# The decays' rows of fourteen scan units: a broadcast transfer from DRAM in place of transpositions on TensorE

**Profile.** One profiled execution on the slowest core, in us unless ns is written; L12 is line 12 of the kernel. 1 busy time (PEld: TensorE's weight loads), 2 busy tenths in 40 slices (PEclk: granted clock), 3 DMA queues, 4 the chain that ended last, 5 costly groups with the idle time before them and its releaser, 6 DMA issues. The chain is left out here.

```text
span 676.5 us, 15941 instructions
## 1 busy us (share of the span) xinstructions
PE 619.1 (92%) x6020; PEld 500.9 (74%) x6020; DVE 428.9 (63%) x1159; ACT 329.5 (49%) x794; POOL 276.9 (41%) x298
## 2 busy tenths in 40 slices
PE   4997999999999999999999999776999999999854
PEld 2546997469999548999845988664788888878744
DVE  6279950664432275443059867659688888899963
ACT  3563334754343664444575352144776966844320
POOL 3000288501011001011044463456485685886883
PEclk9899999999999999999999999966999999999987
DMA  8930241205677003675013010021512201000111
GB/s 262 302 91 1 59 164 44 70 1 148 199 217 221 1 1 93 215 208 160 13 32 122 18 33 16 2 59 47 158 30 82 80 23 38 17 13 2 36 43 48
DMA packets 49035, 57.04 MB, mean 84 GB/s; under 512 B 5824, under 2 KB 38592, under 8 KB 48960
## 3 DMA queue, kind: packets, MB, share of 16 engines
q1 hardware_dynamic: 45888, 49.73, 24.6%
q0 software_dynamic: 3072, 6.30, 3.1%
HBM read 41.26 MB, written 14.75 MB: 83 GB/s over the span
## 5 line engine op out<-in xcount | busy, mean ns | idle before, releaser
L1026 POOL TENSOR_TENSOR og_g<-o_g,gate 128x512 f32<-128x512 f32 x32 | 40.7, 1272 | 256.2 <-DVE o_g L1209 143.3
L894 ACT ACTIVATE hT<-bank,we 128x128 f32<-128x128 f32 x156 | 45.1, 386 | 77.5 <-PE bank L765 77.5
L656 PE MATMUL bank<-xT,wqkv 128*128 128x512 f32 x128 | 62.7, 613 | 0.0
L1314 DVE TENSOR_SCALAR ebuf<-ebuf 128x512 f32<-128x512 f32 x64 | 28.2, 441 | 53.5 <-ACT ebuf L954 53.5
L1224 DVE TENSOR_TENSOR obuf<-bank,we 128x128 f32<-128x128 f32 x39 | 11.2, 287 | 72.3 <-PE bank L775 72.3
L1178 DVE TENSOR_TENSOR sm<-bank,causal 128x512 f32<-128x512 f32 x64 | 41.1, 683 | 17.7 <-PE bank L674 17.7
L954 ACT ACTIVATE ebuf<-bank 128x512 f32<-128x512 f32 x64 | 38.0, 598 | 25.6 <-PE bank L656 22.2
L985 POOL DMA_INDIRECT xn<-eo_sorted,posi x32 | 31.9, 997 | 30.3 <-DMA eo_sorted<-obuf 21.4
L775 PE MATMUL bank<-we,hT 128*128 128x128 f32 x312 | 43.3, 282 | 0.0
L765 PE MATMUL bank<-xTr_all,we 128*128 128x128 f32 x312 | 41.2, 275 | 0.0
L656 PEld LDWEIGHTS bank<-xT,wqkv 128*128 128x128 f32 x128 | 23.2, 193 | 23.3 <-issue 22.6
(11 more groups left out here) (322 smaller groups left out, 1551.3 us busy)
## 6 DMA issues: line engine op xcount, KB each, us to landing
we<-in_we SPq DMA_DIRECT2D x39, 578.0 KB, 4.0
w<-in_we SPq DMA_DIRECT2D x19, 258.0 KB, 3.1
xs_sorted<-zero_t SPq DMA_DIRECT2D x1, 4096.0 KB, 27.1
xs_sorted<-zero_t SPq DMA_DIRECT2D x1, 2496.0 KB, 13.6
eo_sorted<-obuf SPq DMA_DIRECT2D x39, 64.0 KB, 3.8
xTr_all<-xs_sorted SPq DMA_DIRECT2D x9, 256.0 KB, 3.9
wqkv<-in_w_qkv SPq DMA_DIRECT2D x2, 768.0 KB, 8.4
xr<-xs_sorted SPq DMA_DIRECT2D x19, 64.0 KB, 1.8
```

Source lines behind the costliest of these rows:

```text
L656: filled0(pe.matmul(o[:, :], wqkv[:, c:c + P], xT[:, g, :], start=True, stop=True), "qk", g, j)
L894: m = act.activation(hT[:, t % 2, i, :], psum0("eh", t)[:, i * P:(i + 1) * P], ACT.Gelu, bias=bias[:, i:i + 1])
L1026: pool.tensor_tensor(og_g[:, :, :], o_g[:, :, :], gate[:, :, p * P:(p + 1) * P], ALU.mult).then_inc(og_ready, 1)
```

**Starting point.**

| | before |
|---|---|
| time, median of 3 runs | 679.42 us |
| profiled execution, its own time | 678.28 us |
| its span in the profile | 676.5 us |
| PE (TensorE matmul) busy | 619.1 us, 92% |
| DVE (VectorE) busy | 428.9 us, 63% |
| ACT (ScalarE) busy | 329.5 us, 49% |
| POOL (GpSimd) busy | 276.9 us, 41% |
| granted TensorE clock, mean | 0.966 |

**Computes.**

```
xn  = layernorm(x)
s   = mamba2(xn, forward) + flip(mamba2(flip(xn), backward))
x   = x + s * silu(moe(xn))

mamba2: z, xBC, dt = split(x @ in_w.T);  dt = softplus(dt + dt_bias)
        xh, Bm, Cm = split(silu(causal_conv4(xBC)))
        dA = exp(dt * A)                                  # one decay per token and head
        S  = S * dA_t + dt_t * x_t (outer) B_t            # over the tokens
        y  = S C_t + Dp * xh;  y = rmsnorm(y * silu(z)) * norm_w;  return y @ out_w.T
```

**Modification.** Units 0 and 1 keep the transpositions. For units 2 to 15 the decays come from DRAM. Once, TensorE transposes all 128 columns of decays (2 directions x 2 sequences x 8 chunks x 4 heads) in one go, ScalarE copies them out of PSUM and stores them as 128 rows to DRAM. For each of these units ScalarE's queue issues a transfer that reads the unit's rows (2 sequences x 2 KB) and writes them to all 128 partitions of Lm, two units ahead. VectorE's scan then reads Lm and writes Lm in place, with the addend as before. The 28 L jobs of these units leave the list of PSUM jobs and one (decayT) joins it, so that the jobs behind them fall on other banks.

```diff
-    names = conv_names(0) + [("z", 0), ...] + unit_names(0) + conv_names(1)
+    names = conv_names(0) + [("z", 0), ...] + unit_names(0) + conv_names(1) + [("decayT",)]
...
-            names += [("z", u + 1), ("L", u + 1, 0), ("L", u + 1, 1)]
+            names += [("z", u + 1)]
+        if u == 0:
+            names += [("L", 1, 0), ("L", 1, 1)]
...
+            decayT = s1("decayT", P, P)
+            decay_d = nc.dram_tensor("decay_rows", (P, P), F32, kind="Internal").ap()
+            decay_rows = decay_d.rearrange("(d b c h) t -> d c b (h t)", d=2, b=B, c=NT)
...
@@ TensorE, step(u)
                             z_job(u + 1)
-                            L_jobs(u + 1)
+                        if u == 0:
+                            L_jobs(1)
...
                     conv_jobs(1)
+                    o = open1(pe, "decayT")
+                    filled1(pe.transpose(o[:, 0:P], flat_dt(dAz_all), ident[:, :]), "decayT")
...
@@ ScalarE
+                    def load_decays(u):
+                        d, c = UNITS[u]
+                        if u == 2:
+                            act.wait_ge(decay_stored, 16)
+                        act.wait_ge(xE_ready, u - 1)
+                        for b in range(B):
+                            done1(act, "G", u - 2, b)
+                        act.dma_start(Lm[:, u % 2, :, :, :].rearrange("p b h t -> p b (h t)"),
+                                      decay_rows[d, c].partition_broadcast(P)).then_inc(decay_loaded[u % 2], 16)
...
                             z_silu(u + 1)
+                        if u + 2 < NU:
+                            load_decays(u + 2)
...
                     tokens(0)
+                    full1(act, "decayT")
+                    taken1(act.activation(decayT[:, :], psum1("decayT")[:, 0:P], ACT.Copy), "decayT")
+                    done1(act, "decayT")
+                    act.dma_start(decay_d, decayT[:, :]).then_inc(decay_stored, 16)
...
@@ GpSimd, scale_x(u), before xE
-                        for b in range(B):
-                            done1(pool, "L", u, b)
+                        if u >= 2:
+                            pool.wait_ge(scanned, B * (u - 1))
+                        else:
+                            for b in range(B):
+                                done1(pool, "L", u, b)
...
@@ VectorE, scans(u); weights(u) waits for `scanned` in the same way
+                        if u >= 2:
+                            dve.wait_ge(decay_loaded[k], 16 * (u // 2))
                         for b in range(B):
-                            full1(dve, "L", u, b)
-                            if b == 0 and u >= 2:
-                                dve.wait_ge(xE_ready, u - 1)
-                            taken1(dve.tensor_tensor_scan(Lm[:, k, b, :, :]..., psum1("L", u, b)[:, :],
-                                                          ident4..., 0.0, ALU.mult, ALU.add), "L", u, b)
+                            row = Lm[:, k, b, :, :]
+                            if u >= 2:
+                                dve.tensor_tensor_scan(flat(row), flat(row), flat(ident4[:, :, :]), 0.0, ALU.mult, ALU.add
+                                                       ).then_inc(scanned, 1)
+                            else:
+                                full1(dve, "L", u, b)
+                                taken1(dve.tensor_tensor_scan(flat(row), psum1("L", u, b)[:, :], flat(ident4[:, :, :]), 0.0,
+                                                              ALU.mult, ALU.add), "L", u, b)
```

More of the change, by code:

```diff
@@ L234, in mamba_jobs @@
 def mamba_jobs():
-    names = conv_names(0) + [("z", 0), ("sums",), ("pos1",), ("L", 0, 0), ("L", 0, 1)] + unit_names(0) + conv_names(1)
+    names = conv_names(0) + [("z", 0), ("sums",), ("pos1",), ("L", 0, 0), ("L", 0, 1)] + unit_names(0) + conv_names(1) + [("decayT",)]
     for u in range(NU):
@@ L1442, in build @@
             skip_ready, xb_ready = sem("skip_ready"), sem("xb_ready")
+            decayT_ready, decay_stored, scanned = sem("decayT_ready"), sem("decay_stored"), sem("scanned")
+            decay_loaded = [sem(f"decay_loaded{z}") for z in range(2)]
             root1_ready, yh_ready, scaled_ready = sem("root1_ready"), sem("yh_ready"), sem("scaled_ready")
@@ L2111, in scans @@
                         k = u % 2
+                        flat = lambda t: t.rearrange("s h t -> s (h t)")
+                        if u >= 2:
+                            dve.wait_ge(decay_loaded[k], 16 * (u // 2))
                         for b in range(B):
-                            full1(dve, "L", u, b)
-                            if b == 0 and u >= 2:
-                                dve.wait_ge(xE_ready, u - 1)
-                            taken1(dve.tensor_tensor_scan(Lm[:, k, b, :, :].rearrange("s h t -> s (h t)"), psum1("L", u, b)[:, :],
-                                                          ident4[:, :, :].rearrange("s h t -> s (h t)"), 0.0, ALU.mult, ALU.add),
-                                   "L", u, b)
+                            row = Lm[:, k, b, :, :]
[6 more added lines that the diff above has]
+                                                              ALU.mult, ALU.add), "L", u, b)
                     def weights(u):
@@ L2122, in weights @@
                         for b in range(B):
-                            done1(dve, "L", u, b)
+                            if u >= 2:
+                                dve.wait_ge(scanned, B * (u - 2) + b + 1)
+                            else:
+                                done1(dve, "L", u, b)
                             full1(dve, "G", u, b)
```

**After the run.** Run time went up by 1.3%.

The change made the kernel slower: 688.39 us (median of 4 runs, 687.54 to 688.82) against 680.2 us for the kernel before (4 runs, 678.75 to 681.07). The ratio is 1.0131, with a 95% interval from 1.0111 to 1.0150. That is 8 to 9 us lost.

A forecast was written before the change was run, and what follows sets the result against it. The prediction took TensorE to bound the kernel before 632 us, with VectorE close behind, then VectorE and GpSimd. It summed 679.4 - 11 + 5 + 1 = 674.4 us and predicted 674.5 us, range 667.5 to 682.0.

The forecast's parts named there:

- The transfers are issued two units ahead and should be hidden: Decay transfers for 14 units: issued two units ahead, so expected to be hidden.
- the transfers' issue and the new order of banks: Cost allowed for issuing the transfers and for the changed order of PSUM banks: 1 us together.
- TensorE sets the pace, 0.95 us a unit: Stretches of expert and output products: TensorE leads, and each unit with experts saves 0.95 us without its transpositions.
- the saving: Time gained by removing the transpositions of 14 units: a ceiling of about 11 us.
- the scan's operand: Scans reading two SBUF tensors wait for GpSimd: 0.5 us a unit over 14 units, 5 us taken as lost on VectorE.
- the units with experts: Nine units with expert products: 8.5 us saved at full yield.
- The part on the units with output products: Three units with output products: VectorE's 9.53 us allow at most 0.77 us each, 2.3 us saved.
- The tail behind GpSimd's first gather: Units after 632 us, where VectorE and GpSimd lead: removing transpositions gives back nothing.

**Why the prediction was wrong.**

**The measured outcome and its main cause.** The kernel went from 680.2 to 688.39 us, mainly because the first transfer of decays was issued at 476 us among the loads of the experts' first weights. These then landed after up to 6.4 us (3.4 before), TensorE stood still for 3.7 us and then ran about 4 us on the lower level of its clock. With that one transfer left out the changed kernel took 681.9 us, with it issued some microseconds later 682.8 us.

**"The transfers are issued two units ahead and should be hidden" failed.** Thirteen of them were: without any transfer the kernel took 681.7 us, as without the first alone. I took an early issue for a free one, and asked only whether the data come in time for their own reader. Over the 7 us around TensorE's wait (477 to 484 us) the DMA engines were 73% busy without this transfer and 96% with it. The prediction had 1 us for the transfers' issue and the new order of banks together, and nothing for what a transfer does to other loads; it was 6.5 us.

**"TensorE sets the pace, 0.95 us a unit" failed as badly.** Without any transfer the changed kernel is still 1.1 us slower than the one before (681.7 us, against 680.6 us for the latter measured beside it), where the saving and the scan's operand together were to give about 6 us. I had counted 8.5 us for the units with experts. From the scan of unit 2 to that of unit 10 the kernel before takes 100.8 us, and the changed kernel 100.8 as well. That is not the operand's doing alone: with the scan left as it was and 6.9 us of the 14.7 us of transpositions taken away, the kernel took 678.8 us, 1.8 us less, and this stretch 100.1. With the change only for the even units from 4 on, where no scan got longer in this stretch, it took 100.0 us. What all of it would give with the scan left as it was no run measured.

A busy share of 98% had hidden a loop over several engines. In the kernel before ScalarE handed over xs (the convolved x of the next unit) just in time: the transpose of x started at 525.09 us, 0.43 us after xs was done at 524.66. In the changed kernel xs was done at 531.55 and the transpose started at 531.60, after a wait. ScalarE makes xs in a fixed order behind the experts' last steps, which wait for GpSimd, and before that for TensorE's own experts' products. A microsecond of TensorE's work removed ahead of that hand-over mostly became waiting. From 487 us to the first gather TensorE's idle time for ScalarE's xs and x1T (the experts' input) went from nothing to 6.4 us. With the scan left as it was the waiting was instead for VectorE's convolution, 1.8 us where it was 0.2. I also cut the pair at 24.0 us, by the clock and not from mark to mark; it is 25.5 us.

**The part on the units with output products was right in kind, and too high.** I counted three units at 0.77 us, 2.3 us. From the scan of unit 11 to that of unit 14 the kernel before takes 29.8 us and the changed one 28.6, 1.3 us less: two of the three units went from 10.3 to 9.3 us, and the other, with 9.3 us before, took 9.9. The tail behind GpSimd's first gather takes 47 us with either kernel, as foreseen.

**The scan's operand was named, but not its road.** I put 5 us on VectorE. (The working, 0.5 us for each of 14 units, is 7 us and not the "about 6" from which I came to 5.) Scans got longer in five units only, by 1.0 us a unit in four of them and 0.6 us in the fifth. The loss acted on GpSimd: an addition of beta went from 1.26 to 2.35 us and two instructions behind it got longer, which delayed the square roots of the first eight units from 16.3 to 18.7 us after the fourth experts' sum. A size can only be bounded. The kernel without transfers took 681.7 us and the kernel before with the transpositions half taken away 678.8, so about 3 us, and more if the other half would have given something; that the size comes near the 5 us is in part luck. Keeping TensorE's transpositions for the odd units up to 11, and for the first four, brought the kernel to 679.2 us. This kernel also moves no transfer into the experts' first loads, so it lacks both losses.

Put side by side, the runs give -1.8 us for the transpositions as far as they were taken away, +2.9 us for the operand together with the rest of the change, and +6.7 us for the transfers, nearly all of it the first. These are differences along one row of kernels, so that they add up to the measured loss is no check of them.

**What stays open.** The trace shows that the weights' loads were slowed while the DMA engines were 96% busy; it doesn't show in which order the packets of the two queues went. I took apart neither the extra transposition and the store at the start nor the new order of the banks. The kernel with transfers for only eight units (4, 6, 8, 10 and 12 to 15) has the transposition and the store and part of the new order, and is not slower than before, so together they are probably small. From the scan of unit 14 to its end the changed kernel takes 47.4 us, as it does without any transfer (47.4), where the kernel before takes 45.9; where these 1.5 us come from is open.

**What to carry to other kernels.**

A prefetch is free only if nothing urgent is loading when it is issued: look at the DMA share and at the loads in flight at the moment of issue, not only at the time that is left until the reader. An engine that is 98% busy may still be held by a loop of several engines that wait for each other in a fixed order; before its work is taken away, find whether the instruction behind it had its input early or just in time. And moving an operand from PSUM to SBUF changes who meets whom: look at what GpSimd does at that moment.

**What the runs showed of the hardware.**

A VectorE scan that reads two SBUF tensors and a GpSimd operation on large tensors held each other up, as if one waited for the other's instruction to end. Two scans that took 2.33 us in the kernel before took 3.36 us beside GpSimd, whose addition of 128x512 took 2.35 us in place of 1.26: each got longer by about the length of one instruction of the other. The same scan with one operand in PSUM ran beside the same addition at 2.33 us. It isn't so for every GpSimd instruction: in the changed kernel the square roots (128x16) ran beside two such scans at 593.8 us, and took 2.91 us and the scans 2.33, as without each other. The Trainium skill ("GPSIMD Engine Reference", Specifications) says that GpSimd shares its SBUF interfaces with VectorE, with contention for VectorE instructions that have two SBUF inputs; the trace agrees, for the scan too.

The granted clock of TensorE in the changed kernel fell from 1.00 to 0.50 (1.2 GHz) during an idle time of 3.7 us, and the matmuls of the stretch behind it took up to 550 ns, where the shortest of them took 275 ns. Between 20 and 100 us the granted clock was 0.96 in two profiled executions and 0.91 in the others. The span up to the same mark (the scan of unit 0) was 464.8 and 465.2 us in the first and 467.2 to 467.6 us in the others. Two profiles can so differ by 2 us before the first instruction that the change touches.
